# A loop of scatter-adds and the loads of x1, moved between the gathers of a graph kernel's last sums

## The diff under test

The loop over the remaining batches of dense sums is moved from behind GpSimd's last group to the place after the 42nd of the block's 104 groups. After each of the next 25 groups GpSimd issues one of the loads of x1 that SyncE issued in the last stage; the buffer h_in is now allocated for both stages. VectorE waits for all of these loads once, before its first addition of the last stage. (`x1_in` is one new semaphore, which takes the place of `x_in[t]`; FQ, full, last, parts and x_v are as before.)

```diff
+                    def load_x1(t):
+
+                        lo, hi = t * FQ, min((t + 1) * FQ, full)
+                        if lo < hi:
+                            pool.dma_start(h_in[:, lo:hi, :], x_v[:, lo:hi, :]).then_inc(x1_in, 16)
+                        if t == parts - 1 and last:
+                            pool.dma_start(h_in[0:last, full, :], x1_table[full * P:n_nodes]).then_inc(x1_in, 16)
...
-                    more = pool.value_load(counts[0:1, 3:4], min_val=SURE + 1, max_val=NB) - SURE
-                    pool.wait_ge(piece_added, SURE * 16)
-                    with pool.Fori(0, more) as i:
-                        load_pieces(i + SURE)
-                        pool.wait_ge(piece_in, i * 32 + (SURE * 32 + 32))
-                        alone(pool)
-                        add_pieces()
-                        pool.wait_ge(piece_added, i * 16 + (SURE * 16 + 16))
-                        alone(pool)
+                        if b == SURE and turn == 0:
+                            more = pool.value_load(counts[0:1, 3:4], min_val=SURE + 1, max_val=NB) - SURE
+                            pool.wait_ge(piece_added, SURE * 16)
+                            with pool.Fori(0, more) as i:
+                                load_pieces(i + SURE)
+                                pool.wait_ge(piece_in, i * 32 + (SURE * 32 + 32))
+                                alone(pool)
+                                add_pieces()
+                                pool.wait_ge(piece_added, i * 16 + (SURE * 16 + 16))
+                                alone(pool)
+                        t = n - (GC - G0) - SURE * APART - 1
+                        if 0 <= t < parts:
+                            load_x1(t)
...
-                @block.sync
-                def _(sp):
-                    for t in range(parts):
-                        lo, hi = t * FQ, min((t + 1) * FQ, full)
-                        if lo < hi:
-                            sp.dma_start(h_in[:, lo:hi, :], x_v[:, lo:hi, :]).then_inc(x_in[t], 16)
-                        if t == parts - 1 and last:
-                            sp.dma_start(h_in[0:last, full, :], x1_table[full * P:n_nodes]).then_inc(x_in[t], 16)
...
-                        v.wait_ge(x_in[t], (16 if lo < hi else 0) + (16 if t == parts - 1 and last else 0))
+                        if t == 0:
+                            v.wait_ge(x1_in, 16 * (-(-full // FQ) + (1 if last else 0)))
                         v.wait_ge(h_turned, t + 1)
```

More of the change, by code:

```diff
@@ L63, in bass_gnn @@
     APART = 6
-    assert GC + SURE * APART <= n_groups
+    assert GC + SURE * APART + 1 + 25 <= n_groups
     assert n_nodes + W < 2 ** NODE_BITS and (n_groups + n_nodes // W) * 2 ** NODE_BITS <= 2 ** 24
@@ L131, in bass_gnn @@
         stored = [sem(whole, f"stored{u}") for u in range(GROWS)]
-        jumps_set, piece_in, piece_added = (sem(whole, n) for n in ("jumps_set", "piece_in", "piece_added"))
+        jumps_set, piece_in, piece_added, x1_in = (sem(whole, n) for n in ("jumps_set", "piece_in", "piece_added", "x1_in"))
         dst_e = tensor(whole, "dst_e", [P, n_tiles])
@@ L1613, in bass_gnn @@
         with ExitStack() as sums:
+            FQ = 4
+            full = n_nodes // P
+            last = n_nodes - full * P
+            parts = -(-(full + 1) // FQ)
+            x_v = x1_table[0:full * P].rearrange("(b p) d -> p b d", p=P)
             h_t = tensor(sums, "h_t", [D, n_pad])
+            h_in = tensor(sums, "h_in", [P, parts * FQ, D])
             with ExitStack() as c:
@@ L1828, in bass_gnn @@
             with ExitStack() as c:
[L1829 to L1833, removed]
                 ps_f = [bank(c, f"ps_f{i}") for i in range(8)]
-                x_in = [sem(c, f"x_in{t}") for t in range(parts)]
                 h_turned, out_set, out_stored = sem(c, "h_turned"), sem(c, "out_set"), sem(c, "out_stored")
                 block = c.enter_context(nc.Block())
-                x_v = x1_table[0:full * P].rearrange("(b p) d -> p b d", p=P)
                 o_v = out[0:full * P].rearrange("(b p) d -> p b d", p=P)
-                @block.sync
-                def _(sp):
-                    for t in range(parts):
-                        lo, hi = t * FQ, min((t + 1) * FQ, full)
-                        if lo < hi:
-                            sp.dma_start(h_in[:, lo:hi, :], x_v[:, lo:hi, :]).then_inc(x_in[t], 16)
-                        if t == parts - 1 and last:
-                            sp.dma_start(h_in[0:last, full, :], x1_table[full * P:n_nodes]).then_inc(x_in[t], 16)
                 @block.tensor
```

## The computation

```python
h = jnp.maximum(_layernorm(x, axis=-1), 0.0)
x = x + _L0_gnn_ref(h, edge_index, edge_attr_16, ...)      # this x is x1 in the kernel
h = jnp.maximum(_layernorm(x, axis=-1), 0.0)
x = x + _L1_gnn_ref(h, edge_attr_64, ...)

# in _L1_gnn_ref
z_src = z_node[src]
...
alpha = ex / jnp.where(s[dst] == 0, 1.0, s[dst])
h = jax.ops.segment_sum(alpha[:, None] * z_src, dst, num_segments=n_nodes)
```

## Baseline

| | before |
|---|---|
| time, median of 3 runs | 4544.63 us (4527.52 to 4547.49) |
| the profiled execution's own time | 4547.99 us |
| its span | 4546.4 us |
| GpSimd busy | 3213.3 us, 71% |
| TensorE busy | 3411.1 us, 75% |
| VectorE busy | 3492.8 us, 77% |
| gathers of z on GpSimd (L1029), 2225 of them | 2228.9 us busy, 1002 ns each |
| adding of dense sums to x1 (L1693), 16 of them | 26.5 us busy, 1657 ns each |

### Profiler output for the unedited kernel

The page is one execution under the profiler, slowest core; times in us unless marked ns, Lnnn a source line. Parts: engine busy times, 40 slices in busy tenths (PEclk is TensorE's granted clock), DMA queues, the critical chain, the costliest instruction groups (busy, mean ns, idle before and its releaser), DMA issues. The chain is left out here.

```text
span 4546.4 us, 122185 instructions
## 1 busy us (share of the span) xinstructions
PE 3411.1 (75%) x30053; PEld 2904.6 (64%) x30053; DVE 3492.8 (77%) x15234; ACT 924.8 (20%) x2597; POOL 3213.3 (71%) x3260
## 2 busy tenths in 40 slices
PE   0199999994257777777600999999999979999942
PEld 0077777764246666666500898999988967777731
DVE  4499999985279999999960988888888767777712
ACT  0055555553100000000000222222222211111100
POOL 0199999980777777777686777777777277777771
PEclk9999999995677767767655788888888899999955
DMA  2355555551367777777525334434434179999855
GB/s 110 103 163 163 162 162 163 163 148 65 81 171 210 211 208 210 210 209 210 162 82 157 104 105 106 109 105 106 106 108 107 38 252 301 300 305 303 292 154 140
DMA packets 514073, 745.92 MB, mean 164 GB/s; under 512 B 101045, under 2 KB 363306, under 8 KB 512848
## 3 DMA queue, kind: packets, MB, share of 16 engines
q1 hardware_dynamic: 278476, 396.39, 26.9%
q0 software_dynamic: 86048, 182.32, 17.9%
q10 hardware_dynamic: 149494, 166.69, 12.0%
HBM read 567.52 MB, written 177.38 MB: 164 GB/s over the span
## 5 line engine op out<-in xcount | busy, mean ns | idle before, releaser
L1029 POOL DMA_INDIRECT gath<-z_table,src_g x2225 | 2228.9, 1002 | 707.9 <-issue 669.3
L1111 PE MATMUL ps_q<-q_part,low_hot 128*128 128x98 bf16 x9375 | 714.0, 247 | 297.2 <-DVE low_hot L1143 285.2
L1111 PEld LDWEIGHTS ps_q<-q_part,low_hot 128*128 128x128 bf16 x9375 | 599.9, 120 | 411.4 <-DVE low_hot L1143 411.4
L1151 DVE SCALAR_TENSOR_TENSOR picked<-high_row,high_e,ps_q 128x98 bf16<-128x98 f32 x3125 | 786.6, 309 | 23.3 <-PE ps_q L1111 1.3
L1522 PE MATMUL ps_a<-high_hot,low_hot 128*128 128x98 f32 x4096 | 716.1, 333 | 42.8 <-ACT piece_a L1476 14.9
L1522 PEld LDWEIGHTS ps_a<-high_hot,low_hot 128*128 128x128 f32 x4096 | 638.4, 232 | 120.4 <-issue 39.5
L1565 DVE TENSOR_SCALAR high_hot<-count_row,digit_c,alpha_c 128x98 f32<-128x98 f32 x2048 | 694.3, 339 | 1.8 <-issue 1.7
L1761 PE MATMUL ps_w<-rows,hot 128*64 128x128 f32 x4500 | 594.4, 284 | 113.2 <-DMA rows<-stage 64.8
L1564 DVE TENSOR_SCALAR low_hot<-count_row,digit_c 128x128 f32<-128x128 f32 x2048 | 578.6, 283 | 120.1 <-PE ps_a L1522 101.4
L614 POOL TENSOR_TENSOR product<-edge_f,v_edge 128x320 f32<-128x320 f32 x630 | 655.1, 1072 | 5.1 <-DVE r_e L744 5.1
L1761 PEld LDWEIGHTS ps_w<-rows,hot 128*64 128x64 f32 x4500 | 500.8, 141 | 146.9 <-issue 84.1
(11 more groups left out here) (310 smaller groups left out, 2647.6 us busy)
## 6 DMA issues: line engine op xcount, KB each, us to landing
rows<-stage SPq DMA_DIRECT2D x456, 320.0 KB
edge_f<-in_ea ACTq DMA_DIRECT2D x636, 160.0 KB, 2.4
low_b<-lo_tab SPq DMA_DIRECT2D x625, 160.0 KB
stage<-gath SPq DMA_DIRECT2D x193, 320.0 KB
stage<-gath ACTq DMA_DIRECT2D x148, 320.0 KB
gath<-z_table,src_g POOLq DMA_INDIRECT x2225
stage<-gath POOLq DMA_DIRECT2D x104, 320.0 KB
ea<-in_ea SPq DMA_DIRECT2D x636, 40.0 KB, 2.0
```

Of the source, the lines that this page charges most:

```text
L1029: pool.indirect_dma_start(rows[:, j, :], None, z_table, bass.IndirectOffsetOnAxis(ap=src_g[:, t:t + 1], axis=0)).then_inc(rows_in, 16)
L1111: ins = pe.matmul(ps_q[u][:, j * HI:(j + 1) * HI], low_hot[:, u, j * P:(j + 1) * P], q_part[:, k, :], start=(k == 0), stop=(k == 2))
L1151: ins = v.scalar_tensor_tensor(out=picked[:, u, j, :], in0=high_row[:, :], scalar=high_e[:, bass.ds(t, 1)], in1=ps_q[u][:, j * HI:(j + 1) ...
```

## Expected

GpSimd's gathers were taken to pace the last sums: 4419 + 99 + 23 - 6 = 4535 us, sums end 27 later at 4562, 5 to start, last stage 26: 4593, or 4591 as median. Forecast 4590 us, range 4555 to 4630.

## On the chip

Change in run time: +0.78%.

The changed kernel takes 4572.39 us, the median of 4 runs (4566.35 to 4590.44), against 4542.27 us before (4 runs, 4527.52 to 4547.49). The ratio over all these runs is 1.0078 with a 95% interval of 1.0041 to 1.0115: slower by 0.8% (the two medians alone are 30.1 us apart, 0.66%).

A forecast was written before the change was run, and what follows sets the result against it.

The forecast's parts named there:

- The gathers set the pace, not TensorE: At the last sums: TensorE has used up the groups gathered ahead, so whatever stands between GpSimd's gathers delays the last sum.
- A round takes 11 us among the row loads, 99 us for nine: In the middle of the last block: nine loop rounds ahead of the last gathers, 11 us each, add 99 us.
- An x1 load costs 0.9 us of GpSimd, 23 us in all: Between GpSimd's gathers: 26 added issues of x1 loads at 0.9 us each add 23 us.
- Gathers go a little faster, minus 6 us: GpSimd's gathers in the last block: a little faster once the DMA is less loaded, minus 6 us.
- The last stage takes 26 us and 5 us to start: After the sums: the last stage no longer loads, half its traffic is gone; 26 us instead of 38.7, 5 to start.
- The step from the span to the median: At the end of the sum: 4593 us becomes 4591 on the scale of the median; predicted 4590 us.
- The way to the other side: Rival: rounds 8.2 us, x1 load 0.58, last stage 20; end about 4550 us, no change that counts (within 0.5%: 0.12).

## Looking back

### Why the prediction was right

The prediction was 4590 us and slower, in a range of 4555 to 4630; measured were 4572.39 us and a ratio of 1.0078. The direction and the mechanism held, though the interval, from 1.0041 on, leaves it open whether the change costs over 0.5%, as the prediction thought likely. The main cause of the slowdown: GpSimd's nine rounds of loading and adding a batch, which it sits out one after another, now stand ahead of the gathers that pace the end of the sums. They took 100.3 us there in one piece, and GpSimd's loads of x1 another 20.7 us; before, the rounds kept the last stage waiting for only 58.8 us behind the sums. In the traces the sums end 116.2 us later, and the 58.5 us saved behind them and 15.4 us in the last stage don't make up for that: 42.3 us remain. Written out, with the number of batches fixed, and spread between the gathers so that GpSimd doesn't wait, the same rounds and loads ended the sums 67 us earlier, and the kernel took 4505.39 us against 4530.75 us for the kernel before on that chip, a ratio of 0.9949.

**The gathers set the pace, not TensorE.** Held. TensorE was busy 93% while the loop ran and seemed to be the limit there, but it worked on groups gathered ahead. The wait came out some 300 us after the loop had started: TensorE waited 156.1 us for rows from 4250 us to the end of the sums, against 64.8 before. In the five kernels that were traced (before, the change and three variants) the sums ended 26.1 to 26.9 us after GpSimd's last store, though that store moved over 115 us.

**A round takes 11 us among the row loads, 99 us for nine.** Held: 100.3 us. In the kernel before, the first round, 11.0 us, was the right guide, as row loads were running (DMA share 0.82, against 0.80 at the loop's new place); the mean of the next seven, 8.2 us, was not (0.13 once the row loads had ended). The profile shows only 0.55 us for each load of a round, and then 4 us of idle time until it lands. The Trainium skill says why, in Perfetto Trace Analysis, section "DMA Instruction — SWDGE (GPSIMD)": for a DMA of GpSimd the profile's end is the end of descriptor generation, not of the data movement. The trace agrees by the idle time behind those loads, 31.3 us in eight of the rounds.

**An x1 load costs 0.9 us of GpSimd, 23 us in all.** Nearly: 0.805 us, 20.7 us. With SyncE issuing the same loads among the gathers the sums ended 19.4 us earlier than in the changed kernel, and with the loop alone moved the last store left 19.2 us earlier. So they cost their issue time on GpSimd. Contention was hardly seen: the gathers among them took 1.017 us each, against 1.008 in the same stretch before. The Trainium skill says in DMA: Bandwidth & Descriptors, section "Issuing engines are not separate DMA queues", that issuing from several engines saves only the time that the issue takes on the sequencer. The runs agree that this is all that is saved, but with the pacing engine it was 19.4 us of the end.

**Gathers go a little faster, minus 6 us.** About right: loop and x1 loads add up to 121.0 us, and the last store moved by 115.4 us from the block's start, 5.6 us less. The gathers' mean fell by 8 ns, some 4 us over the block's 520; the rest is not accounted for. In the kernel before, they took 1.02 us at a DMA share of 0.93 and 0.96 us late in the block, at 0.49.

**The last stage takes 26 us and 5 us to start.** The 26 us held, 25.2 us from the first addition to the end, but with some luck: that x1's loads leave the stage halves its traffic (12.84 to 6.43 MB), as the prediction said, but it gave no working from there to 26 us. At the 307 GB/s that this stage reached before the change, the rest would take an estimated 21 us; it ran at 244 GB/s. The start was put too long: the first addition came 1.5 us after the sums' last instruction had ended. This is the term of the sum that missed by most, 3.5 us.

**The step from the span to the median.** The prediction took 2 us off its span of 4593 us and forecast 4590 us for the median, 18 us too much. The profiled execution's span was 4588.7 us, but that execution was the slowest of four, and its last block happened to begin within 1.2 us of the trace that the sum was worked out from; that the two spans lie so near is luck in part. The last block, ahead of which nothing was changed, began anywhere from 3627.7 to 3649.9 us in five traces. A sum worked out from one trace carries that scatter, and the span of 4546.4 us it started from lay at the upper end of before: in 17 later runs the kernel before had a median of 4530.75 us and none above 4544.9. The measured interval, 0.4 to 1.15%, holds the 42.3 us (0.93%) that the two traces show.

**The way to the other side.** By the prediction's rival, with 8.2 us a round, 0.58 us a load and a last stage of 20 us, the change would not have counted. None of its three parts came true: 11.1 us, 0.805 us and, from the first addition to the end, 25.2 us.

### What to carry to other kernels

An engine that is far ahead of its consumer is not free: if it paces the last piece of work, as GpSimd did here, every wait put into its order is paid at the end, even when it goes in while the consumer is at its busiest. Before moving work in front of such an engine's remaining work, compare its full length there with the part for which others waited where it stood. Waits of a serial loop of small DMAs can be hidden by spreading the rounds between other work, with the load, the addition and the next load far enough apart; and plain loads are better issued by an engine that doesn't set the pace, which was worth 19.4 us here.

### What the runs showed of the hardware

- GpSimd's time for issuing a DMA followed the pieces more than the bytes: a load of x1 of 256 KB, in 512 rows of 512 bytes, took 0.81 us, a store of a group of 320 KB, in 128 rows of 2560 bytes, 0.59 us, and a load of a batch of 64 KB, in 128 rows of 512 bytes, 0.58 us.
- SyncE's issue of 25 loads of x1, one right behind the other among the gathers, took 27.9 us, 1.1 us each: the shortest 0.39 us, the longest 2.2. The DMA moved 303 GB/s meanwhile, and SyncE's queue 6.07 MB in 28 us, so the issue lasted about as long as the data moved. GpSimd's loads of x1, one every 8 us, took 0.805 us each at a DMA share of 0.95; spaced like that they don't show whether GpSimd would be held in a row of loads.
- A gather's issue took 1.02 us with 0.3 us before it at a DMA share of 0.93, and 0.96 us with the same 0.3 us at 0.47. The round trip of a batch (two loads, then the addition) rose by little more than a third, from 8.1 us at a share of 0.13 to 11.1 us at 0.80.
